# A gated graph block on eight cores: the fp32 Gram unit becomes a split one, the loads are paced, and four orders change

## The diff under test

Unit 0 is split into high and low parts like all others (DIRECT = 0), and the four orders of the similarity are written anew for that. Loads 6 to 31 of x wait for a number of squares, or of Gram units done. The weights w_v, w_o_t and w_grav are loaded in quarters, at given Gram units, and x_own later. Behind the similarity four orders change: ScalarE's in the graph, TensorE's at the start of the layers, and ScalarE's and VectorE's in layer 1 of the last group (there the addition that ends an output row is parted from its statistics). In row_scales the steps of the Gaussian kernel come before those of the other.

```diff
--- before.py
+++ after.py
@@ -34,34 +34,37 @@
 LOADS = [(k, at, at + LOAD_ROWS) for k, rows in enumerate(CHUNKS) for at in range(0, rows, LOAD_ROWS)]
 IN_RING = RING_ROWS // LOAD_ROWS
 FIRST_LOADS = 2
+AFTER_SQUARES = {6: 3, 7: 3, 8: 4, 9: 4, 10: 5, 11: 5, 14: 6, 15: 7}
+AFTER_GRAMS = {12: 2, 13: 2, 16: 3, 17: 4, 18: 4, 19: 5, 20: 5, 21: 6, 22: 6, **{n: n - 16 for n in range(23, 32)}}
+WEIGHTS_FROM, GRAVITY_FROM = 15, 22
 PIECES = [(k, i) for k, rows in enumerate(CHUNKS) for i in range(max(rows // PIECE, 1))]
 SQ_SLOTS, PAIR_SLOTS = 5, 4
-DIRECT = 1
+DIRECT = 0
 TAIL_PAIRS = 2
 
 
 
 
-SIM_TENSOR = ("warm20 reduce0 reduce1 ml0 expand0 ml1 ml2 ml3 expand1 reduce2 gram0 expand2 reduce3 gram1 reduce4 "
-              "expand3 gram2 expand4 gram3 gram4 gram5 reduce5 expand5 gram6 gram7 gram8 gram9 gram10 gram11 gram12 "
-              "reduce6 gram13 expand6 gram14 gram15 gram16 gram17 gram18 gram19 reduce7 gram20 expand7 gram21 "
+SIM_TENSOR = ("warm20 reduce0 reduce1 expand0 ml0 expand1 ml1 ml2 ml3 reduce2 reduce3 expand2 gram0 expand3 reduce4 "
+              "gram1 gram2 expand4 gram3 gram4 gram5 reduce5 gram6 expand5 gram7 gram8 gram9 gram10 gram11 gram12 "
+              "reduce6 gram13 expand6 gram14 gram15 gram16 gram17 gram18 gram19 gram20 reduce7 gram21 expand7 "
               "gram22 gram23 gram24 gram25 gram26 gram27 gram28 gram29")
-SIM_SCALAR = ("square0 square1 wl0 wl1 root0 widen0 wl2 wl3 root1 square2 widen1 mlhi0 mlhi1 mlhi2 mlhi3 square3 "
-              "root2 hi1 widen2 square4 root3 hi2 hi3 square5.0 widen3 root4 square5.1 widen4 hi4 square5.2 hi5 "
-              "square5.3 hi6 hi7 square6.0 root5 widen5 hi8 hi9 square6.1 square6.2 hi10 hi11 hi12 square6.3 "
-              "square7.0 hi13 hi14 root6 hi15 widen6 square7.1 hi16 hi17 square7.2 hi18 square7.3 hi19 hi20 root7 "
-              "hi21 widen7 hi22 oh0 oh1 hi23 hi24 oh2 hi25 hi26 vh0 oh3 hi27 hi28 hi29 hi30 vh1 gh0 gh1 vh2 gh2 "
-              "exps hi31 gh3 vh3")
-SIM_VECTOR = ("one1 wlow0 wlow1 invert0 scale0 wlow2 wlow3 invert1 two2 scale1 invert2 two3 lo1 one3 scale2 scale3 "
-              "two4 one4 invert3 lo2 invert4 lo3 scale4 scale5 scale6 scale7 lo4 add5.2 lo5 add5.3 two5 one5 lo6 "
-              "invert5 lo7 scale8 scale9 lo8 lo9 scale10 scale11 scale12 scale13 lo10 scale14 lo11 add6.2 lo12 "
-              "add6.3 two6 one6 lo13 scale15 invert6 lo14 lo15 scale16 scale17 scale18 lo16 scale19 lo17 add7.2 "
-              "lo18 lo19 add7.3 scale20 two7 one7 lo20 scale21 scale22 invert7 lo21 scale23 lo22 scale24 scale25 "
-              "lo23 lo24 scale26 lo25 ol0 ol1 scale27 scale28 lo26 lo27 scale29 ol2 lo28 scale30 lo29 scale31 lo30 "
-              "lo31 gates ol3")
+SIM_SCALAR = ("square0 square1 wl0 wl1 wl2 root0 wl3 root1 widen0 widen1 square2 hi0 hi1 square3 mlhi0 root2 mlhi1 "
+              "widen2 root3 mlhi2 mlhi3 square4 widen3 square5.0 hi2 hi3 root4 square5.1 hi4 hi5 widen4 square5.2 "
+              "hi6 square5.3 hi7 square6.0 root5 widen5 hi8 hi9 square6.1 hi10 hi11 square6.2 hi12 square6.3 hi13 "
+              "square7.0 root6 hi14 widen6 hi15 hi16 square7.1 hi17 hi18 square7.2 vh0 square7.3 hi19 hi20 hi21 "
+              "hi22 root7 exps widen7 hi23 hi24 oh0 vh1 hi25 hi26 oh1 oh2 hi27 gh0 gh1 hi28 hi29 gh2 vh2 hi30 hi31 "
+              "gh3 vh3 oh3")
+SIM_VECTOR = ("one1 wlow0 wlow1 invert0 invert1 scale0 scale1 wlow2 two2 wlow3 lo0 lo1 two3 one3 invert2 invert3 "
+              "scale2 scale3 two4 one4 scale4 lo2 invert4 lo3 scale5 lo4 scale6 scale7 lo5 add5.2 add5.3 two5 one5 "
+              "lo6 lo7 invert5 scale8 scale9 lo8 lo9 scale10 scale11 lo10 scale12 scale13 lo11 lo12 add6.2 add6.3 "
+              "two6 one6 lo13 scale14 invert6 lo14 scale15 scale16 lo15 lo16 scale17 scale18 lo17 scale19 scale20 "
+              "lo18 add7.2 lo19 add7.3 scale21 lo20 scale22 two7 one7 lo21 lo22 invert7 scale23 scale24 lo23 "
+              "scale25 lo24 scale26 scale27 lo25 ol0 scale28 lo26 lo27 lo28 scale29 ol1 lo29 scale30 scale31 lo30 "
+              "lo31 gates ol2 ol3")
 SUMMED_BY_TENSOR = (0, 2)
 SIM_POOL = ("row5.1.0 row5.1.1 row5.1.2 row5.1.3 row6.1.0 row6.1.1 row6.1.2 row6.1.3 row7.1.0 row7.1.1 row7.1.2 "
-            "row7.1.3 vl0 vl1 gl0 gl1 vl2 vl3 mls0 gl2 mls1 mls2 gl3 mls3")
+            "row7.1.3 gl0 vl0 gl1 vl1 gl2 vl2 vl3 mls0 mls1 mls2 gl3 mls3")
 
 
 
@@ -381,20 +384,34 @@
             if last > RING_ROWS:
 
                 sp.wait_ge(scaled, (last - RING_ROWS) // 2)
+            if n in AFTER_SQUARES:
+                sp.wait_ge(squared, AFTER_SQUARES[n])
+            elif n in AFTER_GRAMS:
+                sp.wait_ge(grams_done, AFTER_GRAMS[n])
             load(n)
         sp.dma_start(c["adj"][:], adj).then_inc(small_in, 16)
         sp.dma_start(c["bias"][:], bias.rearrange("(p a) -> p a", a=1)).then_inc(small_in, 16)
         for name, source in (("gate", gate), ("log_sigma", log_sigma)):
             sp.dma_start(c[name][:], source.to_broadcast([P, 1])).then_inc(small_in, 16)
 
+        def quarter(name, source, t, landed):
+            sp.dma_start(c[name][:, t, :], source.rearrange("(t p) d -> p t d", p=P)[:, t, :]).then_inc(landed, 16)
+
         sp.wait_ge(ml_done, NT)
-        sp.dma_start(c["raw_v"][:], w_v.rearrange("(t p) d -> p t d", p=P)).then_inc(v_in, 16)
-        sp.dma_start(c["raw_o"][:], w_o_t.rearrange("(t p) d -> p t d", p=P)).then_inc(o_in, 16)
+        for t in range(NT):
+            sp.wait_ge(grams_done, WEIGHTS_FROM + t // 2)
+            quarter("raw_o", w_o_t, t, o_in)
+        for t in range(NT):
+            sp.wait_ge(grams_done, WEIGHTS_FROM + 2 + t // 2)
+            quarter("raw_v", w_v, t, v_in)
+
+        sp.wait_ge(reduced, len(CHUNKS))
+        for t in range(NT):
+            sp.wait_ge(grams_done, GRAVITY_FROM + t // 2)
+            quarter("raw_g", w_grav, t, g_in)
         for b in range(GROUP):
+            sp.wait_ge(grams_done, GRAVITY_FROM + 2 + b // 2)
             sp.dma_start(c["x_sb"][:, b, :], x_own[b]).then_inc(shared["xb_in"][b], 16)
-
-        sp.wait_ge(reduced, len(CHUNKS))
-        sp.dma_start(c["raw_g"][:], w_grav.rearrange("(t p) d -> p t d", p=P)).then_inc(g_in, 16)
 
         sp.wait_ge(scaled, PAIRS_ALL - 2)
         for b in range(GROUP):
@@ -455,18 +472,18 @@
             last.then_inc(ml_taken, 1)
 
         def v_part(t):
-            act.wait_ge(v_in, 16)
+            act.wait_ge(v_in, 16 * NT)
 
             act.wait_ge(scaled, (RING_ROWS + 2 * PIECE) // 2)
             nc.scalar.activation(c["v_hi"][:, t, :], c["raw_v"][:, t, :], ACT.Copy).then_inc(v_high, 1)
 
         def o_part(t):
-            act.wait_ge(o_in, 16)
+            act.wait_ge(o_in, 16 * NT)
             act.wait_ge(scaled, (RING_ROWS + 4 * PIECE) // 2)
             nc.scalar.activation(c["o_hi"][:, t, :], c["raw_o"][:, t, :], ACT.Copy).then_inc(o_high, 1)
 
         def g_part(t):
-            act.wait_ge(g_in, 16)
+            act.wait_ge(g_in, 16 * NT)
             act.wait_ge(scaled, PAIRS_ALL - 4)
             nc.scalar.activation(c["g_hi"][:, t, :], c["raw_g"][:, t, :], ACT.Copy).then_inc(g_high, 1)
 
@@ -716,7 +733,7 @@
                 "flags product11 product12 product13 degrees0 degrees1 degrees2 degrees3 product14 product15 "
                 "mix0 mix1 spread mix2 mix3")
 GRAPH_SCALAR = ("rows0 rows1 rows2 rows3 count0.0 count0.1 count1.0 count1.1 full0 count2.0 count2.1 full1 count3.0 "
-                "count3.1 last2 last3 last0 last1 full2 full3 own0 own1 own2 own3 full4 full5 full6 full7 own4 own5 "
+                "count3.1 last2 last3 last0 last1 full2 full3 full4 full5 own0 own1 own2 own3 full6 full7 own4 own5 "
                 "root graph0 graph1 graph2 graph3 own6 own7 column")
 GRAPH_VECTOR = ("high0 high1 part0 part1 high2 high3 late0 late1 late2 late3 count0 count1 count2 count3 "
                 "left2 left3 top2 top3 left0 left1 top0 top1 raise replace2 replace3 replace0 replace1 flags "
@@ -1124,7 +1141,7 @@
 PAIRS = GROUP // 2
 DOWN = list(range(NT))[::-1]
 FIRST_ON_PE = 2
-TENSOR_ORDER = ([("mix", 1, 0), ("mix", 1, 1), ("h_t", 0, 0), ("h_t", 0, 1), ("mix", 1, 2),
+TENSOR_ORDER = ([("mix", 1, 0), ("mix", 1, 1), ("h_t", 0, 0), ("mix", 1, 2), ("h_t", 0, 1),
                  ("h_t", 0, 2), ("h_t", 0, 3), ("mix", 1, 3)]
                 + [("t_l", 0, t) for t in DOWN] + [("t_g", 0, 3), ("t_g", 0, 2), ("h_t", 1, 0), ("h_t", 1, 1)]
                 + [("t_g", 0, 1), ("t_g", 0, 0), ("h_t", 1, 2), ("h_t", 1, 3), ("v", 0, 0)]
@@ -1456,7 +1473,7 @@
                 nc.scalar.activation(root_idle[:], c["eps"][:], ACT.Sqrt)
 
             def gauss_part(g):
-                act.wait_ge(row_step, g * ROW + ROW - 1)
+                act.wait_ge(row_step, g * ROW + ROW - 2)
                 for b in range(GROUP):
                     nc.scalar.activation(k_mat[:, b, :], masked[g]["g"][:, b, :], ACT.Copy,
                                          scale=row[g]["g"][:, 3, b:b + 1]).then_inc(k_gauss_ready, 1)
@@ -1518,18 +1535,18 @@
```

(63 more changed lines are left out.)

## What the kernel has to compute

```python
# layer 0: xn = x as (n, b, l)
x_norm = xn / jnp.maximum(jnp.linalg.norm(xn, axis=-1, keepdims=True), 1e-12)
mean_sim = jnp.einsum('nbl,mbl->nm', x_norm, x_norm) / B
# the 153 largest of each row (self left out) are kept: A; An = dinv * A * dinv
xw = jnp.einsum('nbl,lo->nbo', xn, adj)
out = jnp.einsum('sd,sbl->dbl', An, xw) + bias
x = layernorm(x + out)
# layer 1: h = x
z_l, z_g, v = h @ W_lang.T, h @ W_grav.T, h @ W_V.T
A_l = relu(cosine(z_l, z_l)) without the diagonal
A_g = exp(-distance2(z_g) / (2 sigma^2)) without the diagonal
K = w * row_stochastic(A_l * mask) + (1 - w) * row_stochastic(A_g * mask)
x = layernorm(h + (K @ v) @ W_O.T)
```

## Baseline

| What (core 4) | Value |
|---|---|
| TensorE matmul (PE) busy | 266.9 us, 94% of the span |
| VectorE (DVE) busy | 212.9 us, 75% |
| ScalarE (ACT) busy | 157.6 us, 56% |
| GpSimd (POOL) busy | 62.1 us, 22% |
| mean granted TensorE clock | 0.953 |
| PE share of the chain that ended last | 71% |
| x_ring loads | 32 of 512 KB, median 10.9 us from issue to landing |
| PE busy from 30 to 60 us | 9.13, 9.42 and 7.16 of each 10 us |
| granted clock from 30 to 60 us | 0.83, 1.00 and 0.66 |
| PE busy from 60 to 140 us | 80.00 of 80 us |

### One profiled run, no edit

The page is one execution under the profiler, slowest core; times in us unless marked ns, Lnnn a source line. Parts: engine busy times, 40 slices in busy tenths (PEclk is TensorE's granted clock), DMA queues, the critical chain, the costliest instruction groups (busy, mean ns, idle before and its releaser), DMA issues.

```text
span 283.2 us, 4056 instructions; the slowest of 8 cores (279.2 to 283.2 us)
## 1 busy us (share of the span) xinstructions
PE 266.9 (94%) x1484; PEld 229.1 (81%) x1484; DVE 212.9 (75%) x365; ACT 157.6 (56%) x258; POOL 62.1 (22%) x78
## 2 busy tenths in 40 slices
PE   8899899599999999999999999998999999999891
PEld 3789787588898898888878989886888988988670
DVE  0356979899979999992879976188886174797984
ACT  3558795196348138439469934006446323838764
POOL 4000070043007000208754555000000010211310
PEclk9899979778898899999999999999999999999998
DMA  6999996059037503040000000013000000000033
GB/s 172 276 296 297 337 323 230 1 163 334 24 82 248 199 6 144 1 136 14 0 1 1 2 2 2 0 37 111 2 1 0 2 0 0 3 0 0 37 115 148
DMA packets 10246, 26.56 MB, mean 94 GB/s; under 512 B 1392, under 2 KB 1520, under 8 KB 10224
## 3 DMA queue, kind: packets, MB, share of 16 engines
q1 hardware_dynamic: 10224, 26.29, 29.4%
HBM read 24.18 MB, written 2.10 MB: 93 GB/s over the span
## 4 chain that ended last, share of the span: by engine, by line
PE 71%; DVE 12%; ACT 8%; issue 4%; DMA 3%; ACTq 0%; SPq 0%; DVEq 0%
PE bank L654 19%; PE bank L661 10%; PE bank L1269 7%; PE bank L1271 7%; PE bank L1270 7%; PE bank L609 3%; PE bank L815 3%; DMA x_ring<-in_x 3%; PE bank L658 2%; ACT signs L874 2%; DVE stats L1599 2%; PE bank L632 2%; PE bank L640 2%; DVE sq L521 2%; PE bank L774 1%
## 5 line engine op out<-in xcount | busy, mean ns | idle before, releaser
L654 PE MATMUL bank<-xn_lo,xn_hi 128*128 128x512 f32 x248 | 97.2, 421 | 0.6 <-DVE xn_lo L561 0.5
L661 PE MATMUL bank<-xn_hi 128*128 128x256 f32 x248 | 72.5, 292 | 0.0
L654 PEld LDWEIGHTS bank<-xn_lo,xn_hi 128*128 128x128 f32 x248 | 50.5, 204 | 9.4 <-DVE xn_lo L561 1.2
L661 PEld LDWEIGHTS bank<-xn_hi 128*128 128x128 f32 x248 | 50.7, 204 | 2.9
L555 DVE TENSOR_TENSOR xn<-x_ring,bank 128x1024 f32<-128x1024 f32 x32 | 37.9, 1215 | 10.4 <-PE bank L640 10.3
L444 ACT ACTIVATE xn_hi<-xn 128x1024 fp32r<-128x1024 f32 x31 | 32.6, 1055 | 23.1 <-DVE xn L555 14.0
L561 DVE TENSOR_TENSOR xn_lo<-xn,xn_hi 128x1024 fp32r<-128x1024 f32 x31 | 38.8, 1264 | 5.5 <-ACT xn_hi L444 5.5
L420 ACT ACTIVATE sq<-x_ring 128x2048 f32<-128x2048 f32 (+1 forms) x17 | 30.5, 1803 | 6.6 <-DMA x_ring<-in_x 6.6
L491 POOL TENSOR_TENSOR sq<-sq 128x512 f32<-128x512 f32 x12 | 16.2, 1381 | 69.6 <-ACT sq L420 69.6
L658 PE MATMUL bank<-xn_hi 128*128 128x256 f32 x62 | 18.1, 292 | 0.0
L1624 DVE TENSOR_TENSOR t_lo<-bank,t_hi 128x512 fp32r<-128x512 f32 x16 | 10.6, 680 | 7.0 <-ACT t_hi L1425 7.0
(11 more groups left out here) (255 smaller groups left out, 616.2 us busy)
## 6 DMA issues: line engine op xcount, KB each, us to landing
x_ring<-in_x SPq DMA_DIRECT2D x32, 512.0 KB, 10.9
x_sb<-in_x_own SPq DMA_DIRECT2D x8, 256.0 KB, 6.5
out<-raw_o SPq DMA_DIRECT2D x8, 256.0 KB, 2.0
raw_l<-in_L_gnn_W_lang SPq DMA_DIRECT2D x4, 256.0 KB, 7.7
raw_v<-in_L_gnn_W_V SPq DMA_DIRECT2D x1, 1024.0 KB, 9.5
raw_o<-in_L_gnn_W_O SPq DMA_DIRECT2D x1, 1024.0 KB, 11.6
raw_g<-in_L_gnn_W_grav SPq DMA_DIRECT2D x1, 1024.0 KB, 5.3
x_next<-in_x_own SPq DMA_DIRECT2D x4, 256.0 KB, 3.2
```

The costliest lines, as they stand in the source:

```text
L654: nc.tensor.matmul(banks[t][:], left, xn_lo[:, s, j, :], start=first and (t > 0 or DIRECT == 0), stop=last_row and t > 0, skip_group_check ...
L661: return nc.tensor.matmul(hh(banks, t).rearrange("p (m n) -> p m n", n=P), left, blocks[:, a:b + 1:b - a, :], start=False, stop=last_row, ...
```

## Measured

Change in run time: +4.2%.

The changed kernel takes 296.72 us (median of four runs, 295.21 to 298.52), the kernel before 285.0 us beside it: a ratio of 1.0415, with a 95% interval of 1.0372 to 1.0459. It is 11.7 us slower. The profiled execution took 297.61 us; core 3 was the slowest with 295.8 us, the other cores lie between 289.1 and 294.4 us.

What follows compares the result with a forecast made beforehand. TensorE was taken as filled between about 60 and 262 us, with room only in opening, hand-over and last 20 us; gains of 0.8, 1.2 and 0.6 us made 285.1 - 2.6 = 282.5 us, range 279.5 to 286.0.

Steps and rivals of the forecast that it cites:

- I take them, and the weights in quarters, as neutral: Loads of x and weights: pacing the loads of x and loading the weights in quarters were counted as no gain or loss.
- the way to the other side: Chunk 5's last rows land late, its norm chain slips about 3 us: 287.5 us; slower by over 0.5% given 0.14.
- Opening: First Gram unit in high and low parts saves 1.1 us, weight product maybe about 1 us later: 0.8 us gained.
- Hand-over: Chunk 5, between norm reduction and expansion: Gram unit 6 fills most of TensorE's 1.79 us gap, 1.2 us gained.
- Tail: Last kernel matrix: its combination starts about 0.7 us earlier with an output row's statistics behind it, 0.6 us gained.
- The clock: TensorE's granted clock: less idle time may help it, with no size counted.

## Review

### Why the prediction was wrong

A gain of 2.6 us was forecast, 282.5 us; the kernel takes 296.7 us, 11.7 us more than before. The direction was wrong, and the time lies far above the range.

**The main cause is a wait of ScalarE for a weight, early in its order.** The rounding of the first quarter of w_v to its high part was put ahead of the last square of the last chunk of x, while w_v's loads were put later: behind the paced loads of x and those of w_o_t, in quarters behind Gram units 17 and 18. ScalarE waited 7.08 us for them in the profiled core. It works in order, so the square and the high parts of x behind it waited along, TensorE ran out of Gram units and stood 4.66 us, and its clock was then granted at 0.50, 1.2 GHz, for the 5 us from 110 to 115 us. With this step moved five places later and nothing else changed the kernel took 288.62 us, 8.1 us less, with the clock at 1.00 from 100 to 120 us. Put into the kernel before, together with the paced loads of the weights and the own rows and with nothing else, it made that 1.0199 times as long (1.0145 to 1.0253). The Trainium skill, "TensorE: Matmul & The Clock Gate", section "Architectural detail: the array is 16× 32×32, not 1× 128×128", says that ScalarE and VectorE take their queue strictly in order; the traces agree, with a square that started only at 106.33 us, behind the rounding, though its last load had left at 92.4 us and landed 3.5 us later.

**It takes both, the early place and the late loads.** Moving the step alone gave 288.62 us; taking out all waits of the loads of x and of the weights on squares and Gram units, with the step left early, gave 288.51 us; both together gave 284.17 us. So each of the two costs some 4 us by itself, and another 4 us arise only where they meet. These times weren't taken on one chip; on the chip of the 288.51 us the kernel before took 282.4 us, which would put the early step, with the new orders around it, at up to 6 us.

**The step that failed first: "I take them, and the weights in quarters, as neutral".** The paced loads were priced at nothing, and the new orders were read only up to chunk 5 and in the tail. That the rounding of w_v had moved from behind Gram unit 26's high part to ahead of chunk 7's last square stood in the diff, as did the wait of its load for Gram unit 17; the one set against the other shows a wait of a load's whole landing time. The missing term was 8.1 us with the loads as changed.

**The paced x was the second part.** The prediction named a late load of chunk 5's last rows as the way to the other side, at 287.5 us, and held it less likely. It happened: ScalarE waited 5.01 us before one of that chunk's squares, and the reduction of its norms stood 4.12 us. With x unpaced and all else as changed the kernel took 290.96 us, 5.8 us less; with the step of w_v moved, taking out the waits of x and of the weights brought 4.5 us more (288.62 to 284.17 us). The load that came late was not the one named, which waits for the seventh square, but those ahead of it, which wait for the second Gram unit: SyncE issues its loads in order, so one wait holds back all behind it. The Trainium skill, "DMA: Bandwidth & Descriptors", section "Anatomy of one DMA — SWDGE (gpsimd) path", says that a wait on a semaphore is done by the issuing sequencer and not by the DMA engines; the trace agrees, with five loads leaving one behind the other from 39.52 us on. The same waits in the kernel before cost nothing (282.6 against 282.4 us). There that Gram unit is finished about 5 us earlier (a median of 30.6 against 35.9 us over the cores), which fits, but this alone wasn't tried.

**Opening, forecast 0.8 us gained.** No gain shows. The forecast's own terms were a saving of 1.1 us in the first Gram unit against a later weight product of about 1 us, which leaves 0.1 us and not 0.8. The saving needs the full clock: the unit took 4.7 us in the profiled core, at a mean clock of 0.64. And the third reduction, with the same work of TensorE ahead of it in both orders, starts at a median of 22.6 us against 19.9 us before: 2.7 us later, not 1. The reason given, two scalings of VectorE, is not the one that the trace shows. TensorE now meets its first expansion ahead of the weight product and stands before it, 3.78 us in the profiled core and 0.96 to 2.61 us in the others, because ScalarE has put three splits of w_lang ahead of the first root, and in the profiled core stood 2.61 us before them until the weight had landed. It is the same mistake as with w_v, at the start. With the step of w_v moved and no waits of loads the reduction of chunk 5 comes at 49.6 us, against 48.9 us in the kernel before. But the two come from different runs, and on the chip of the 49.6 us the kernel before with the early rounding, whose opening is the old one, has this reduction at 49.6 us too. So over the whole opening neither a gain nor a loss is shown.

**Hand-over, forecast 1.2 us gained.** The mechanism was right: Gram unit 6 fills the gap before the expansion. With x unpaced the expansion comes 5.0 us after the reduction, with a unit of about 3.0 us in it, against 2.9 us before: 0.9 us gained. In the changed kernel the wait ahead of the reduction took it back.

**Tail, forecast 0.6 us gained.** The last kernel matrix starts 7.5 us after the distance step ahead of it (269.79 to 277.30 us), against 7.9 us before (257.29 to 265.20 us): 0.4 us. From its start to the end of the span it is 18.5 us against 18.0 us, so the 0.4 us is given back, and nothing arrives at the end.

**The clock, not counted.** It was taken as something that less idle time could only help; the new idle times brought it down. For the profiled core the granted clock is 0.78 from 100 to 120 us, where the same core before had 0.96.

What stays open: the split of the 8.1 us between idle time and clock was read from windows and not measured by itself, and whether the early rounding would cost anything with w_v loaded whole and as early as before wasn't tried. The kernel before alone took 285.0 us beside the changed kernel and 282.4 us on another chip, at clocks of about 0.96 and 0.98, so the 8.1, 5.8 and 4 us hold to about 2.6 us. Differences on one chip are firmer: the early rounding with the paced loads of the weights cost the kernel before 6 us; with the weights free, x's waits cost 8.6 us; with x free, the weights' waits 2.5 us; with the step moved, both sets of waits 4.5 us.

### What to carry to other kernels

Before an engine's order is priced by its busy time, go through each step that waits on a load, and set the event that releases the load against the steps around it: a wait at that place costs what is left of the load's landing time to everything behind it on that engine, whether or not it needs the load. Loads may be paced if the pacing event still comes a landing time ahead of their use; when another engine's order is changed, that event moves, and the pacing has to be checked again. A step that is needed only much later, such as the rounding of a weight, belongs behind the last piece of work that feeds the filled engine.

### What the runs showed of the hardware

Idle time of about 5 us on TensorE was followed by a stretch at half clock: 0.50 from 110 to 115 us after 4.66 us of idle time, and 1.00 in the same window where that idle time was removed. It is so on all eight cores of the changed kernel: after 4.6 to 5.5 us of idle time the first Gram matmul takes 0.79 to 0.80 us, where after 1.00 us of idle time, with the step moved, it takes 0.50 us. The half-clock stretch costs on top of the wait.

A level of 0.81 stood beside that, and it set the time by more than the change did. With the rounding of w_v moved behind Gram unit 24's high part, in one execution cores 0, 1 and 4 were granted 0.81 from 130 to 240 us and cores 2 and 3 1.00, with TensorE busy for 109 of the 110 us in each. The kernel before took 282 to 286 us at 0.95 to 0.98, and about 300 us at 0.87 to 0.89. It isn't a matter of the chip alone: on one chip the kernel before was at 0.87 to 0.89 in all of seven runs, the changed kernel with the step moved at 0.95 to 0.98 in all of four. What decides it stays open.
